# Expert stage of a gated transformer layer: up-projection three units ahead, gated product in place in PSUM, weights' low part on GpSimd

## The edit

The up-projection runs three units ahead of the down-projection instead of two, with four up banks in PSUM; three experts' weights are prepared ahead instead of two. The gated product is written back into its up bank, and a_high and a_low are read from there and are four deep. The silu runs two units ahead. VectorE makes the gated product of unit k+1 before a_low of unit k. The weights' low part moves from VectorE to GpSimd, behind the scaled product of each odd unit; ScalarE writes the weights' high part behind a_high of each odd unit, where it stood behind a_high of each even one.

```diff
-            G0, U0, A0 = 0, 2, 4
+            G0, U0, A0 = 0, 2, 6
+            UB, AHEAD = 4, 3
...
+                def prepares(k, last):
+                    return k % 2 == 1 and (not last or k // 2 + AHEAD < EB)
...  # TensorE
-                            if not (last and k >= UE - 2):
-                                if k % 2 == 0:
-                                    pe.wait_ge(w_low_ready, e + (k // 2 + 2))
-                                pe.wait_ge(gated, 2 * e + (k + 3))
-                                up(k + 2)
+                            if not (last and k >= UE - LEAD):
+                                if (k + LEAD) % 2 == 0:
+                                    pe.wait_ge(w_low_ready, e + ((k + LEAD) // 2 + 1))
+                                pe.wait_ge(silu_ready, 2 * e + (k + 2))
+                                pe.wait_ge(low_ready8, 2 * e + (k + 1))
+                                up(k + LEAD)
                             down(e, k)
...  # ScalarE
-                            if not (last and k == UE - 1):
-                                gate(e, k + 1)
+                            if not (last and k >= UE - 2):
+                                act.wait_ge(g_ready, 2 * e + (k + 3))
+                                act.wait_ge(scaled_ready, 2 * e + (k + 1))
+                                gate(k + 2)
                             act.wait_ge(gated, 2 * e + (k + 3))
                             act.wait_ge(d_done, 2 * e + (k + 1))
-                            nc.scalar.copy(a_high[:, k % 2, :], act_f[:, k % 2, :]).then_inc(high_ready8, 1)
-                            if k % 2 == 0 and k // 2 < slots(last):
-                                s = (k // 2 + 2) % EB
-                                act.wait_ge(expert_in[s], 32 // EB * (e + (k // 2 + 2 - s)) + 32)
+                            nc.scalar.copy(a_high[:, k % UB, :], ps[:, U0 + k % UB, :]).then_inc(high_ready8, 1)
+                            if prepares(k, last):
+                                s = (k // 2 + AHEAD) % EB
+                                act.wait_ge(expert_in[s], 32 // EB * (e + (k // 2 + AHEAD - s)) + 32)
+                                act.wait_ge(d_done, 2 * e + (k + 3))
                                 nc.scalar.copy(w_high[:, s, :], w_raw[:, s, :]).then_inc(w_high_ready, 1)
...  # GpSimd
                             nc.gpsimd.tensor_tensor(scaled[:, n, :], silu[:, n, :], c_rows[:, s, 512 * n:512 * n + 512],
                                                     ALU.mult).then_inc(scaled_ready, 1)
+                            if prepares(k, last):
+                                s = (k // 2 + AHEAD) % EB
+                                pool.wait_ge(w_high_ready, e + (k // 2 + AHEAD + 1))
+                                nc.gpsimd.tensor_tensor(w_low[:, s, :], w_raw[:, s, :], w_high[:, s, :].bitcast(F32),
+                                                        ALU.subtract).then_inc(w_low_ready, 1)
...  # VectorE
-                            gate(e, k)
-                            if k % 2 == 1 and k // 2 < slots(last):
-                                s = (k // 2 + 2) % EB
-                                dve.wait_ge(w_high_ready, e + (k // 2 + 3))
-                                nc.vector.tensor_tensor(w_low[:, s, :], w_raw[:, s, :], w_high[:, s, :].bitcast(F32),
-                                                        ALU.subtract).then_inc(w_low_ready, 1)
+                            if not (last and k == UE - 1):
+                                dve.wait_ge(u_ready, 2 * e + (k + 2))
+                                dve.wait_ge(scaled_ready, 2 * e + (k + 2))
+                                gate(k + 1)
                             dve.wait_ge(high_ready8, 2 * e + (k + 1))
-                            nc.vector.tensor_tensor(a_low[:, k % 2, :], act_f[:, k % 2, :],
-                                                    a_high[:, k % 2, :].bitcast(F32), ALU.subtract
+                            nc.vector.tensor_tensor(a_low[:, k % UB, :], ps[:, U0 + k % UB, :],
+                                                    a_high[:, k % UB, :].bitcast(F32), ALU.subtract
                                                     ).then_inc(low_ready8, 1)
```

More of the change, by code:

```diff
@@ L1255, in up @@
                 three(ps[:, G0 + n, :], slice(FF, 2 * FF), h_high[:, r], h_low[:, r], s, True, g_ready)
-                three(ps[:, U0 + n, :], slice(0, FF), h_high[:, r], h_low[:, r], s, True, u_ready)
+                three(ps[:, U0 + k % UB, :], slice(0, FF), h_high[:, r], h_low[:, r], s, True, u_ready)
             with ExitStack() as ph:
@@ L1282, in _ @@
                 def _(pool):
-                    for s in range(2):
+                    for s in range(AHEAD):
                         pool.wait_ge(w_high_ready, s + 1)
@@ L1292, in _ @@
                                                 ).then_inc(h_low_ready, 1)
-                    pool.wait_ge(w_low_ready, 2)
+                    pool.wait_ge(w_low_ready, AHEAD)
                     pool.wait_ge(h_low_ready, 2)
@@ L1397, in build @@
                 scaled = sb("scaled", [P, 2, 512], F32, ph)
-                act_f = sb("act_f", [P, 2, 512], F32, ph)
-                a_high = sb("a_high", [P, 2, 512], F32R, ph)
-                a_low = sb("a_low", [P, 2, 512], F32R, ph)
+                a_high = sb("a_high", [P, UB, 512], F32R, ph)
+                a_low = sb("a_low", [P, UB, 512], F32R, ph)
                 acc_t = sb("acc_t", [P, S], F32, ph)
@@ L1415, in turns @@
                     body(NE - EB, True)
-                def slots(last):
-                    return EB - 2 if last else EB
+                LEAD = 3
+                def prepares(k, last):
+                    return k % 2 == 1 and (not last or k // 2 + AHEAD < EB)
                 @block.sync
@@ L1433, in body @@
                                 load_expert(sp, e + EB + s, s)
-                                sp.wait_ge(scaled_ready, 2 * e + (2 * s + 4))
+                                sp.wait_ge(scaled_ready, 2 * e + (2 * s + 2))
                                 sp.sem_inc(sp_passed8, 1)
@@ L1447, in down @@
                         s, n = k // 2, k % 2
-                        pe.wait_ge(low_ready8, 2 * e + (k + 3))
-                        three(ps[:, A0 + n, :], slice(2 * FF, 2 * FF + D), a_high[:, n, :], a_low[:, n, :], s,
+                        pe.wait_ge(low_ready8, 2 * e + (k + 2))
+                        three(ps[:, A0 + n, :], slice(2 * FF, 2 * FF + D), a_high[:, k % UB, :], a_low[:, k % UB, :], s,
                               False, d_done)
@@ L1453, in _ @@
                         nc.tensor.matmul(ps[:, A0 + n, :], zeros[:, 0:P], zeros[:, :], start=True, stop=True)
+                    pe.wait_ge(silu_ready, 1)
+                    up(2)
                     def body(e, last):
                         for k in range(UE):
-                            if not (last and k >= UE - 2):
-                                if k % 2 == 0:
-                                    pe.wait_ge(w_low_ready, e + (k // 2 + 2))
-                                pe.wait_ge(gated, 2 * e + (k + 3))
-                                up(k + 2)
+                            if not (last and k >= UE - LEAD):
[4 more added lines that the diff above has]
+                                up(k + LEAD)
                             down(e, k)
@@ L1475, in _, with gate @@
                 def _(act):
-                    def gate(e, k):
-                        act.wait_ge(g_ready, 2 * e + (k + 1))
-                        act.wait_ge(scaled_ready, 2 * e + (k + 1))
+                    def gate(k):
                         nc.scalar.activation(silu[:, k % 2, :], ps[:, G0 + k % 2, :], ACT.Silu).then_inc(silu_ready, 1)
-                    gate(0, 0)
+                    for k in range(2):
+                        act.wait_ge(g_ready, k + 1)
+                        gate(k)
                     def body(e, last):
                         for k in range(UE):
-                            if not (last and k == UE - 1):
-                                gate(e, k + 1)
+                            if not (last and k >= UE - 2):
+                                act.wait_ge(g_ready, 2 * e + (k + 3))
+                                act.wait_ge(scaled_ready, 2 * e + (k + 1))
+                                gate(k + 2)
                             act.wait_ge(gated, 2 * e + (k + 3))
                             act.wait_ge(d_done, 2 * e + (k + 1))
-                            nc.scalar.copy(a_high[:, k % 2, :], act_f[:, k % 2, :]).then_inc(high_ready8, 1)
-                            if k % 2 == 0 and k // 2 < slots(last):
-                                s = (k // 2 + 2) % EB
-                                act.wait_ge(expert_in[s], 32 // EB * (e + (k // 2 + 2 - s)) + 32)
+                            nc.scalar.copy(a_high[:, k % UB, :], ps[:, U0 + k % UB, :]).then_inc(high_ready8, 1)
[3 more added lines that the diff above has]
```

(23 more changed lines are left out.)

## The computation

```python
h2 = _rmsnorm(x, ffn_norm_w).reshape(Bx * Tx, Dx)          # 1024 x 128
...
combine = jnp.zeros((N, E), x.dtype).at[jnp.arange(N)[:, None], topi].add(gw)
def body(acc, we):
    wu, wd, ce = we                                        # 128x256, 128x128, 1024
    ug = h2 @ wu
    u, g = (ug[:, :DFF], ug[:, DFF:])
    return (acc + ce[:, None] * (jax.nn.silu(g) * u @ wd), None)
y2, _ = jax.lax.scan(body, jnp.zeros_like(h2), (W_up, W_down, combine.T))
```

## Where the time went without the edit

| | before |
|---|---|
| time, median of 3 runs | 856.19 us (855.58 to 856.71) |
| profiled execution | 856.71 us, span 856.7 us |
| expert stage, 740 to 760 us: TensorE busy | 18.70 of 20 us, granted clock 1.00 |
| the same stretch: VectorE, ScalarE, GpSimd busy | 16.51, 12.04, 11.64 us |
| starts of neighbouring matmuls there | 0.23 us apart |
| w_low on VectorE, mean of 30 in the stage | 1.558 us |
| scaled product on GpSimd, mean of 64 | 1.343 us |

### One profiled run, no edit

How to read it: one execution, slowest core, us unless ns; L and a number is a source line. 1 busy time by engine, 2 the same in 40 slices (tenths; PEclk the granted TensorE clock), 3 DMA queues, 4 the chain that set the end, 5 groups by cost and what they waited for, 6 DMA issues and landing times. The chain is left out here.

```text
span 856.7 us, 16799 instructions
## 1 busy us (share of the span) xinstructions
PE 687.7 (80%) x5254; PEld 480.4 (56%) x5274; DVE 545.1 (64%) x855; ACT 387.5 (45%) x871; POOL 216.0 (25%) x184
## 2 busy tenths in 40 slices
PE   2167467699999979988872997999998659999995
PEld 1156455456555546643341676777767547676763
DVE  5144579867767757740028597777773548888885
ACT  2133300066667646667731206555552136565653
POOL 6413150000000000000004004444442135555552
PEclk9577755589999989999986899999999769999998
DMA  3743351132123123312301000000000054545430
GB/s 96 146 102 81 88 148 49 29 97 82 56 85 109 57 58 88 105 34 62 83 2 61 1 1 1 1 1 2 1 1 2 1 177 141 165 136 167 145 115 25
DMA packets 44052, 59.99 MB, mean 70 GB/s; under 512 B 10157, under 2 KB 37967, under 8 KB 43748
## 3 DMA queue, kind: packets, MB, share of 16 engines
q1 hardware_dynamic: 40132, 56.48, 22.7%
q10 hardware_dynamic: 2880, 1.29, 0.9%
q0 software_dynamic: 992, 1.61, 0.8%
HBM read 53.21 MB, written 6.06 MB: 69 GB/s over the span
## 5 line engine op out<-in xcount | busy, mean ns | idle before, releaser
L816 ACT ACTIVATE probs<-ps 126x512 f32<-126x512 f32 x320 | 172.9, 596 | 157.5 <-PE ps L719 155.1
L854 DVE TENSOR_REDUCE mx<-ps 128x8 f32<-128x1008 f32 x160 | 188.6, 1204 | 51.7 <-PE ps L706 49.4
L706 PE MATMUL ps<-k_one,q_all 128*128 128x126 bf16 x1152 | 103.7, 242 | 11.1 <-DVE mx L854 7.4
L1513 POOL TENSOR_TENSOR scaled<-silu,c_rows 128x512 f32<-128x512 f32 x64 | 85.9, 1343 | 83.9 <-ACT silu L1480 65.4
L706 PEld LDWEIGHTS ps<-k_one,q_all 128*128 128x128 bf16 x1152 | 81.3, 109 | 44.0 <-DVE mx L854 29.4
L719 PE MATMUL ps<-q_all,k_two 128*126 128x256 bf16 x576 | 95.5, 284 | 5.8 <-DMA v_two<-v_scratch 3.6
L727 PE MATMUL ps<-probs,v_two 126*9 126x256 f32 x1152 | 89.2, 381 | 8.3 <-ACT probs L816 8.3
L1187 POOL TENSOR_TENSOR pn<-pw,recips 128x1024 f32<-128x1024 f32 x32 | 60.6, 1892 | 116.7 <-DVE recips L1216 116.7
L1162 ACT ACTIVATE pw<-ps,neg_m 128x256 f32<-128x256 f32 x128 | 58.9, 472 | 57.1 <-DVE neg_m L1202 57.1
L719 PEld LDWEIGHTS ps<-q_all,k_two 128*126 128x126 bf16 x576 | 58.2, 136 | 43.0 <-issue 23.0
L595 POOL DMA_DIRECT2D q_all<-neg_p x12 | 6.1, 512 | 247.1 <-DVE neg_p L877 247.1
(11 more groups left out here) (215 smaller groups left out, 1074.2 us busy)
## 6 DMA issues: line engine op xcount, KB each, us to landing
c_rows<-expert_weight_scratch SPq DMA_DIRECT2D x32, 512.0 KB, 3.9
k_one<-k_scratch SPq DMA_DIRECT2D x36, 252.0 KB, 2.7
k_two<-k_scratch SPq DMA_DIRECT2D x36, 252.0 KB
w_raw<-in_W_up SPq DMA_DIRECT2D x32, 128.0 KB, 3.0
v_two<-v_scratch SPq DMA_DIRECT2D x36, 70.9 KB
k_scratch<-k_out SPq DMA_DIRECT2D x10, 252.0 KB
q_all<-q_scratch SPq DMA_DIRECT2D x2, 1024.0 KB, 10.3
w_raw<-in_W_down SPq DMA_DIRECT2D x32, 64.0 KB, 3.1
```

What stands on the lines that cost most here:

```text
L706: last = nc.tensor.matmul(ps[:, S1 + 2 * (g % 2) + j // 2, col:col + KC], q_all[:, half, pair, q:q + P], k_tile(pair), start=True, stop=True)
L816: nc.scalar.activation(probs[:, g % 2, 2 * b:2 * b + 2, :].rearrange("k h q -> k (h q)"), ps[0:KC, s2_bank(stage, 2 * g + b), :], ACT.Exp) ...
L854: nc.vector.tensor_reduce(mx[:, s, 4 * g:4 * g + 4, :].rearrange("p h t -> p (h t)"), ps[:, b:b + 2, 0:4 * KC].rearrange("p b (n k) -> p b ...
L1513: nc.gpsimd.tensor_tensor(scaled[:, n, :], silu[:, n, :], c_rows[:, s, 512 * n:512 * n + 512], ALU.mult).then_inc(scaled_ready, 1)
```

## On the chip

Change in run time: +7.7%.

The kernel takes 920.08 us (median of 4 runs, 917.67 to 921.95) against 856.08 us before (4 runs, 855.58 to 856.71). The ratio is 1.0765, 95% interval 1.0727 to 1.0803: 64.0 us slower.

A forecast was written before the change was run, and what follows sets the result against it. TensorE was the nearest bound (4.15 of 4.78 us per expert), but a 7.15 us loop would set the pace: 856 us before, plus 66, less 1.5, gives 921; 4 for the clock makes 925 us, range 908 to 950.

The forecast's parts named there:

- a ring over one expert: Expert stage: in-order queues and waits across GpSimd, VectorE, TensorE and ScalarE close a loop of 7.15 us per expert.
- the order does not fit, though GpSimd's work does: GpSimd's queue: its own work, about 3.8 us an expert, would fit; the order of its instructions and waits does not.
- The length of the ring: From a_high's start through w_high, w_low, scaled, gated, a_low, six matmuls and silu: 7.15 us, against 4.78 an expert.
- The ring's excess: Expert stage: 2.37 us more per expert than 4.78, 28 times, 66 us in all.
- TensorE's clock: TensorE idles over a third of each loop; half clock adds 1.2 us a loop on six matmuls; 4 us allowed.
- The give-back of the last three experts: End of the expert stage: the last three experts prepare no weights and give back some 1.5 us.
- The strongest way to the other side: ScalarE reaches the weights early, GpSimd never waits, TensorE's 4.15 us sets the pace: about 837 us; faster given 0.05.
- What the change was to bring to VectorE and GpSimd: Expert stage: the weights' low part leaves VectorE for GpSimd, taking work off VectorE; no separate size given.

## Afterwards

### Why the prediction was right

It forecast 925 us (908 to 950) for the 856 us before, and 920.08 us was measured.

The main cause, as forecast: moving the weights' low part to GpSimd, behind the scaled product of each odd unit k, closes a ring over one expert. In order: ScalarE's a_high of k, then w_high, GpSimd's w_low, GpSimd's scaled product of k+1, VectorE's gated product of k+1, VectorE's a_low of k, TensorE's down-projection of k and gate matmuls of k+4, ScalarE's silu of k+4, ScalarE's a_high of k+2. A turn takes 6.95 us in the trace, where an expert took 4.78 us before, and over 28 such turns the difference is 61 of the 64.0 us lost. With w_low issued one unit later on GpSimd (and so one fewer made ahead of the stage) and nothing else moved, the kernel took 846.22 us, beside 854.83 us for the kernel before on the same chip; with w_high moved up on ScalarE 867.80 us, a turn of 5.30 us; with VectorE's two operations exchanged 890.66 us, a turn of 6.12 us; with w_low done twice 957.28 us, the shortest turns 0.96 us longer.

The step "the order does not fit, though GpSimd's work does": right. GpSimd has 2 x 1.27 + 1.015 = 3.6 us of work in a turn of 6.95 us and idles 103.2 us in the stage before w_low, waiting for ScalarE.

The length of the ring, forecast at 7.15 us as a sum of its pieces: 0.20 us too long, because three pieces overlap the next one by more than was put. The silu was put at its full 0.60 us, but the next a_high starts 0.50 us after it (812.97 and 813.47 us); a_low starts 0.61 us after the gated product, put at 0.68; from a_high's start to w_high's end are 1.00 us, put at 1.04. The scaled product was put at 1.40 us, from a row in which VectorE's a_low ran beside it at first; it takes 1.27 us. That error did no harm, by luck: the sum also left out handovers of 0.08 us before w_low and 0.10 us behind the scaled product, and from w_high's end to the gated product's start lie 2.41 us, for 2.40 forecast. The ring's excess is then 28 x (6.95 - 4.78) = 61 us, for a forecast of 66.

TensorE's clock, for which 4 us were allowed: 3.8 us by the turns (28 x 7.085 less 28 x 6.95). Only the stretch from the down-projection's start to the silu differs from turn to turn, 1.69 to 2.80 us. So the longest turn lost 1.1 us, near the 1.2 us put for six matmuls at half clock. In the five long turns, 7.29 to 8.05 us, the granted clock was 0.79 to 0.87. Busy time by stretch of after (us of the stretch; busy us and instructions of TensorE's matmuls, its loads, VectorE, ScalarE, GpSimd; then the granted clock, the DMA share and GB/s):

```profile
702.00:709.00 7.00, 5.16 (x22) 3.61 (x20) 2.52 (x4) 2.67 (x5) 3.53 (x4) 1.00 0.32 103
709.00:716.00 7.00, 4.81 (x14) 3.83 (x15) 2.51 (x4) 2.67 (x5) 2.41 (x3) 0.76 0.35 103
```

In the first, TensorE ran at the 2.4 GHz level throughout, in the second for part of it at 1.2 GHz, and the turn that began at 706.9 us took 8.05 us. Together 61 and 3.8 us make 65, and the stage grew by 64.0 us.

The give-back of the last three experts, put at 1.5 us, was mis-sized: the last five units, 893.84 to 904.62 us, took 10.8 us, where the last five before took 11.1 (834.44 to 845.51 us). 0.3 us is all that shows there.

The strongest way to the other side, that ScalarE gets to the weights early and TensorE's 4.15 us sets the pace for 837 us, did not come: w_high started right behind a_high in each turn. The run with w_low one unit later comes nearest, and stays at 4.51 us per expert, by a ring that goes round in two.

What the change was to bring to VectorE and GpSimd did come, off the path. a_low's longest falls from 1.485 us to 0.693 us, w_low on VectorE (1.558 us in the mean, for 384 elements) is gone, and the scaled product on GpSimd is down from 1.343 to 1.270 us. In the trace before, 28 of the 30 w_low on VectorE started 0.04 to 0.15 us behind a scaled product on GpSimd, took 1.56 to 1.67 us, and each ended 0.41 to 0.42 us after that scaled product did; the two that started before one took 0.55 us. So the 28 seem to have stood still until GpSimd was done. Likewise the five a_low that started while a scaled product ran took 0.76 to 1.49 us, the other 59 at most 0.69. The Trainium skill, SBUF — State Buffer, section "Who interferes with whom", says that a VectorE instruction with both inputs in SBUF contends with a GpSimd instruction that reads SBUF. By that, the trace agrees: before, w_low and a_low had both inputs in SBUF, and those that started behind a scaled product took 0.76 us and more; after, a_low takes one input from PSUM, 33 of the 64 started while GpSimd was at work, and none took over 0.693 us. No run left w_low on VectorE with the rest of the change, so what these gains are worth by themselves is not shown.

### What to carry to other kernels

When work moves to an engine that is half idle, add up the rings and not the engine: follow each in-order queue and each wait from an operation back to its own next turn, and divide the length by the experts (or tiles) that one turn spans. A lead of three and a deeper set of buffers were in the changed kernel, and its ring, which closes over one expert, was 6.95 us long all the same; with the waiting instruction one unit later in its queue the ring closed over two, and that turned 64 us lost into 8.6 us won. When one order is exchanged to open a ring, look for the next one: with a_low first, a ring of 6.12 us stood right behind the one of 6.95.

### What the runs showed of the hardware

After the change TensorE idled some 2.6 us before the down-projection in a turn of 6.94 us, and yet the granted clock was 0.99 or 1.00 in 16 of the 28 turns. In the other 12 it was 0.79 to 0.91, and five of these were long, 7.29 to 8.05 us; the other seven took 6.94 to 7.03 us, as the turns at full clock did. With w_low done twice, the turns 0.96 us longer and the idle time with them, the clock was 0.77 to 0.91 in every 20 us stretch from 700 to 860 us, and 19 of 28 turns were 8.07 to 9.25 us long instead of 7.9. By the turns, the lower clock costs at most 3.8 us in the one kernel and 14.8 us in the other. With TensorE idle 0.92 us before the down-projection (w_high moved up) the clock was 1.00 in each 20 us stretch from 700 to 860 us.

The gated product written back into PSUM takes 0.697 us in the median, against 0.675 us into SBUF, and a_high read from PSUM 0.584 us in the mean, against 0.621 us from SBUF: in place costs VectorE 0.02 us and saves ScalarE 0.04.
